# Seven products for eight in more blocks of a gated first layer, with a compact linear-attention state and a reordered start

**Profile.** One profiled execution on the slowest core, in us unless ns is written; L12 is line 12 of the kernel. 1 busy time (PEld: TensorE's weight loads), 2 busy tenths in 40 slices (PEclk: granted clock), 3 DMA queues, 4 the chain that ended last, 5 costly groups with the idle time before them and its releaser, 6 DMA issues.

```text
span 2393.8 us, 31577 instructions; the slowest of 8 cores (2390.2 to 2393.8 us)
## 1 busy us (share of the span) xinstructions
PE 2350.3 (98%) x11360; PEld 1076.3 (45%) x11360; DVE 954.5 (40%) x1321; ACT 663.1 (28%) x1098; POOL 239.1 (10%) x462
## 2 busy tenths in 40 slices
PE   6999999999999999999999999999999999999998
PEld 3444444444444444444444444444444444444443
DVE  5467842222243222227544777322222522222253
ACT  4787211111111111112326851111111111111110
POOL 1111100000000000000011111000000000000000
PEclk9999999999999999999999999999999999999999
DMA  7345965555554545557963469545455555555576
GB/s 145 56 75 87 155 138 88 88 89 88 87 88 85 88 85 89 86 90 143 192 116 61 74 105 166 115 80 91 85 89 88 89 88 88 89 88 88 86 133 133
DMA packets 84965, 239.11 MB, mean 100 GB/s; under 512 B 9424, under 2 KB 9552, under 8 KB 84304
## 3 DMA queue, kind: packets, MB, share of 16 engines
q0 software_dynamic: 63936, 195.06, 49.2%
q1 hardware_dynamic: 20880, 42.03, 7.2%
HBM read 415.32 MB, written 16.78 MB: 181 GB/s over the span
## 4 chain that ended last, share of the span: by engine, by line
PE 94%; DVE 2%; issue 1%; ACT 1%; DMA 1%; SPq 0%; DVEq 0%; ACTq 0%
PE pX L898 41%; PE pZ L898 20%; PE pu L701 10%; PE pY L898 10%; PE pu L742 5%; PE pG L794 3%; DMA xin<-x 1%; PE pG L803 1%; PE pH L890 1%; PE pG L890 1%; PE pT_x L663 0%; DVE xn_tile L992 0%; PE pH L865 0%; PE pH L874 0%; ACT L1472 0%
## 5 line engine op out<-in xcount | busy, mean ns | idle before, releaser
L898 PE MATMUL pX<-region,ring 128*128 128x512 bf16 x4608 | 1030.3, 379 | 0.0
L898 PEld LDWEIGHTS pX<-region,ring 128*128 128x128 bf16 x4608 | 450.7, 98 | 542.5
L898 PE MATMUL pZ<-region,ring 128*128 128x512 bf16 x2304 | 520.8, 379 | 0.5 <-DVE ring L1249 0.5
L898 PEld LDWEIGHTS pZ<-region,ring 128*128 128x128 bf16 x2304 | 225.3, 98 | 272.0 <-issue 0.6
L1287 DVE TENSOR_TENSOR ring<-ring,ring 128x2048 bf16<-128x2048 bf16 x72 | 88.2, 1225 | 588.5 <-PE pY L898 588.5
L898 PE MATMUL pY<-region,ring 128*128 128x512 bf16 x1152 | 260.4, 379 | 0.0
L1272 DVE TENSOR_TENSOR ring<-ring,ring 128x2048 bf16<-128x2048 bf16 x72 | 88.2, 1225 | 385.7 <-PE pX L898 385.7
L898 PEld LDWEIGHTS pY<-region,ring 128*128 128x128 bf16 x1152 | 112.7, 98 | 135.7
L701 PE MATMUL pu<-xn,w1b 128*128 128x512 bf16 x576 | 139.2, 385 | 2.2 <-DVE xn L1007 2.2
L584 POOL DMA_DIRECT2D ring<-h2t x128 | 67.5, 530 | 706.0 <-PE pX L898 549.0
L701 PE MATMUL pu<-xn,w2b 128*128 128x512 bf16 x576 | 137.7, 382 | 0.0
(11 more groups left out here) (134 smaller groups left out, 1793.1 us busy)
## 6 DMA issues: line engine op xcount, KB each, us to landing
ring<-h1t POOLq DMA_DIRECT2D x128, 512.0 KB, 7.0
ring<-h2t POOLq DMA_DIRECT2D x128, 512.0 KB, 6.9
w1b<-w1t POOLq DMA_DIRECT2D x64, 256.0 KB, 5.4
w2b<-w2t POOLq DMA_DIRECT2D x64, 256.0 KB, 6.3
ring<-w3t POOLq DMA_DIRECT2D x32, 512.0 KB, 10.7
xin<-x SPq DMA_DIRECT2D x16, 512.0 KB, 9.3
xf_t<-xf SPq DMA_DIRECT2D x32, 256.0 KB, 6.1
res<-xf_t SPq DMA_DIRECT2D x32, 256.0 KB, 10.5
```

Of the source, the lines that this page charges most:

```text
L898: op = pe.matmul(bank[:, :], w[:, kc * 128:(kc + 1) * 128], region[b][:, kc * 512:(kc + 1) * 512], start=(start and kc == 0), stop=True, s ...
```

**Timings so far.**

| what | value |
| --- | --- |
| time, median of 3 runs | 2398.97 us (2396.8 to 2795.78) |
| the profiled execution | 2395.41 us |
| its span, slowest core | 2393.8 us |
| cores' spans | 2390.2 to 2393.8 us |
| granted TensorE clock, every core | 0.997 or 0.998 of full |
| PE busy | 2350.3 us (98%), 11360 products |
| DVE busy | 954.5 us (40%) |
| ACT busy | 663.1 us (28%) |
| POOL busy | 239.1 us (10%) |
| DMA | 239.11 MB, mean 100 GB/s |

**Computes.**

```python
xn = _layernorm(x)
# attention: normalises xn again, then q, k, v and alpha = sigmoid(. @ Wa + ba), k normalised per head
def step(S, inp):
    q_t, k_t, v_t, a_t = inp
    S = a_t[..., None] * S + k_t[..., None] * v_t[..., None, :]
    o_t = jnp.einsum('bhji,bhj->bhi', S, q_t)
    return (S, o_t)
attn = outs @ Wo + xn
# feed-forward: _tlin(x, w, s) = einsum('bsi,oi->bso', x, w) * s
h = silu(_tlin(xn, w1_w, w1_s)) * _tlin(xn, w2_w, w2_s)      # 1024 -> 4096, "U"
h = gelu(_tlin(h, h1_w, h1_s))                               # 4096 -> 4096
h = gelu(_tlin(h, h2_w, h2_s))                               # 4096 -> 4096
out = x + attn + _tlin(h, w3_w, w3_s)                        # 4096 -> 1024
```

**Modification.**

- U's blocks by seven products are 6 to 23 in the first half and 2 to 23 in the second, instead of 6 to 19 in both.
- The state becomes one tile of 128x256 with a 64-wide column block for each pair of heads. Its update is two operations over all heads, and the products that make and read it are halves of 64x64.
- `o_sb` takes the place of the queries (region 6), `wo` that of the masked scores (region 7, whose layout changes), and `wo` is loaded after the fourth state chunk. Region 9 keeps the `tx` sums until block 23 is done.
- `T4` of the first layer, which shares region 6, is made in the layer's pair 0 instead of in the slots.
- At the start the copies of the transposed tiles move from VectorE to ScalarE, the second norm's scalars are worked out once for all tiles, and the order of the steps and the loads changes.
- Of the last four stores each waits for its own result instead of for all four.

```diff
-W_FIRST, W_END = 6, 20
+W_FIRST, W_END = (6, 2), 24
...
-TX_AT = (4, 5, 6, 7)
+TX_AT = ((4, 5, 6, 7), (0, 1, 2, 3))
...
-        S_bf = [sb(f"Sbf{p}", [128, 128], BF16) for p in range(NIC)]
+        S_bf = sb("S_bf", [128, NIC * 64], BF16)
...
+                    one = h == 1 and c == LAYER_PAIRS[2] - 1
+                    for n, q in enumerate((0, 3, 1, 2)):
                         i = 4 * c + q
+                        sp.wait_ge(ve_out, N_W * h + 4 * c + (n + 1 if one else 4))
...
-            gp.wait_ge(x_ld[3], 16)
+            gp.wait_ge(x_ld[1], 16)
             load_u(0, 0)
-            gp.wait_ge(x_ld[5], 16)
+            gp.wait_ge(x_ld[4], 16)
             load_u(0, 1)
-            gp.wait_ge(x_ld[7], 16)
+            gp.wait_ge(x_ld[6], 16)
             load_u(0, 2)
...
-                    if i - 3 == W_END - 1:
+                    if i == 23:
+                        gp.wait_ge(pe_o, NCH * h + 4)
                         gp.dma_start(out=wo[:, :], in_=wo_d.rearrange("q c o -> q (c o)")).then_inc(wo_ld, 16)
...
                         for p in range(NIC):
-                            v0 = n * DI + p * 128
-                            pe.matmul(kv_bank[:, p * 128:(p + 1) * 128], ktm[p][:, n * 128:(n + 1) * 128],
-                                      v_tm[:, v0:v0 + 128], start=True, stop=True, skip_group_check=True)
+                            for b in (0, 64):
+                                v0, k0 = n * DI + p * 128 + b, n * 128 + b
+                                pe.matmul(kv_bank[b:b + 64, p * 64:(p + 1) * 64], ktm[p][:, k0:k0 + 64],
+                                          v_tm[:, v0:v0 + 64], start=(p == 0), stop=True,
+                                          tile_position=(0, b), skip_group_check=True)
...
-                            op = pe.matmul(o_bank[:, p * CHUNK:(p + 1) * CHUNK], S_bf[p][:, :],
-                                           q_sb[p][:, n * CHUNK:(n + 1) * CHUNK],
-                                           start=False, stop=True, skip_group_check=True)
+                            for b in (0, 64):
+                                op = pe.matmul(o_bank[b:b + 64, p * CHUNK:(p + 1) * CHUNK],
+                                               S_bf[b:b + 64, p * 64:(p + 1) * 64],
+                                               q_sb[p][b:b + 64, n * CHUNK:(n + 1) * CHUNK],
+                                               start=False, stop=True, tile_position=(b, b),
+                                               skip_group_check=True)
...
             def ln():
                 ln_stats(0)
                 ln_stats(1)
-                for tt in range(NT128):
-                    ln_scale(tt)
-                    if tt + 2 < NT128:
-                        ln_stats(tt + 2)
-                    xn_back(tt)
...
+                ln_scale(0)
+                ln_stats(2)
+                ln_scale(1)
+                ln_stats(3)
+                ln_scale(2)
+                ln_scale(3)
+                for tt in range(4, NT128):
+                    ln_stats(tt)
+                    if tt > 4:
+                        ln_scale(tt - 1)
+                ln_scale(NT128 - 1)
+                ln_var2()
...
+                    if 0 <= k - SC_AT - 1 < NCH:
...
+                        ve.tensor_tensor(S_dec[:, :].rearrange("q (p i) -> q p i", i=64),
+                                         S_bf[:, :].rearrange("q (p i) -> q p i", i=64),
+                                         cend[:, n:NIC * NCH:NCH].unsqueeze(2).broadcast_to([128, NIC, 64]),
+                                         ALU.mult).then_inc(ve_sd, 1)
+                        ve.wait_ge(ve_sd, e + 1)
+                        ve.tensor_tensor(S_bf[:, :], pG[n % 2][:, 0:NIC * 64], S_dec[:, :],
+                                         ALU.add).then_inc(ve_s, 1)
...
-                        if st and c == 0:
-                            ve.wait_ge(ac_g, 4 * (NHC * h + LAYER_OFF[st]))
+                        if c == 0:
+                            if st:
+                                ve.wait_ge(ac_g, 4 * (NHC * h + LAYER_OFF[st]))
+                            else:
+                                ve.wait_ge(pe_wo, N_W * (h + 1))
                             for q in range(NPC):
                                 act_sum(h, st, "T4", q)
...
+            def xn_back0(g):
+                ac.wait_ge(pe_tx, g + 1)
+                ac.copy(tile_cols(xn, g), pT_xn[ln_bank(g)][:, :]).then_inc(ac_xe, 1)
```

More of the change, by code:

```diff
@@ L93, with in_blocks, by_blocks, block_no @@
 U_ORDER = [i // 2 + NKC * (i % 2) for i in range(NHC)]
-U_UNIT = [(i, ti) for ti in range(NTT) for i in range(3)]
-U_UNIT += [(i, ti) for i in range(3, NHC) for ti in range(NTT)]
-W_FIRST, W_END = 6, 20
[L103 to L123, removed]
-TX_AT = (4, 5, 6, 7)
+U_UNIT = [[(i, ti) for ti in range(NTT) for i in range(3)], [(i, ti) for i in range(3) for ti in range(NTT)]]
+U_UNIT = [u + [(i, ti) for i in range(3, NHC) for ti in range(NTT)] for u in U_UNIT]
+W_FIRST, W_END = (6, 2), 24
+W_INDEX = []
+for _h in range(2):
+    _order = [(i - (name == "P4"), name) for i in range(W_FIRST[_h], W_END + 1)
+              for name in ("P1", "P5", "P4", "P6", "P3", "P2", "P7")]
+    _order = [(i, name) for i, name in _order if W_FIRST[_h] <= i < W_END]
+    W_INDEX.append({step: n + 1 for n, step in enumerate(_order)})
+def in_blocks(h, i):
+    return W_FIRST[h] <= i < W_END
+def by_blocks(h, k):
+    return in_blocks(h, k // 2)
+def block_no(h, i):
+    return (W_END - W_FIRST[0]) * h + i - W_FIRST[h]
+def w_count(h, i, name):
+    return len(W_INDEX[0]) * h + W_INDEX[h][i, name]
+def w_all(h):
+    return sum(len(x) for x in W_INDEX[:h + 1])
+def u_all(h):
+    return sum(N_U - 2 * (W_END - W_FIRST[x]) for x in range(h + 1))
+def u_count(h, k):
+    return u_all(h - 1) + (k if k < 2 * W_FIRST[h] else k - 2 * (W_END - W_FIRST[h])) + 1
+def u_done(h, i):
+    return u_count(h, max(k for k, u in enumerate(U_UNIT[h]) if u[0] == i))
+TX_AT = ((4, 5, 6, 7), (0, 1, 2, 3))
 EARLY = 3
@@ L219, in build_program @@
         ve_xe = sem("ve_xe")
+        ac_xe = sem("ac_xe")
+        ac_r1 = sem("ac_r1")
+        ve_r1 = sem("ve_r1")
         ac_x2 = sem("ac_x2")
@@ L255, in build_program @@
         pe_o = sem("pe_o")
+        ve_sd = sem("ve_sd")
         ve_s = sem("ve_s")
@@ L299, in build_program @@
         ban, gam, bet, s1c, s2c, hs1c, hs2c, s3c = (col[name] for name, _ in CONSTS)
-        S_bf = [sb(f"Sbf{p}", [128, 128], BF16) for p in range(NIC)]
+        S_bf = sb("S_bf", [128, NIC * 64], BF16)
         stats = [sb(f"stats{i}", [128, 12], F32) for i in range(3)]
-        mvcol = [sb(f"mvcol{i}", [128, 8], F32) for i in range(NT128)]
+        mvall = sb("mvall", [128, NT128 * 8], F32)
+        mvcol = [mvall[:, 8 * i:8 * i + 8] for i in range(NT128)]
         cc = sb("cc", [128, 2], F32)
-        cend = [sb(f"cend{p}", [128, NCH], F32) for p in range(NIC)]
+        cend = sb("cend", [128, NIC * NCH], F32)
         ring_base = top
@@ L351, in build_program @@
         cinv = [sb(f"cinvp_s{i}", [128, TH], BF16) for i in range(2)]
+        S_dec_at = top
         k2 = [sb(f"k2p_s{i}", [128, TH], BF16) for i in range(2)]
+        top = S_dec_at
+        S_dec = sb("S_dec", [128, NIC * 64], F32)
         top = region_at[6]
@@ L355, in build_program @@
         ktm = [sb(f"ktm_q{p}", [128, NCH * 128], BF16) for p in range(NIC)]
+        top = region_at[6]
+        o_sb = sb("o_sb", [128, NIC * TH], BF16)
         top = region_at[7]
-        pm = [sb(f"pm_q{p}", [128, NCH * 2 * CHUNK], BF16) for p in range(NIC)]
-        top = region_at[9]
-        o_sb = sb("o_sb", [128, NIC * TH], BF16)
+        pm = sb("pm", [128, NCH * NIC * 2 * CHUNK], BF16)
+        top = region_at[7]
         wo = sb("wo", [128, NIC * D], BF16)
@@ L551, in load_u @@
             def load_u(h, i):
-                if i - 3 in U_DONE:
-                    gp.wait_ge(pe_u, N_S * h + U_DONE[i - 3])
+                if i >= 3 and in_blocks(h, i - 3):
+                    gp.wait_ge(pe_wu, w_count(h, i - 3, "P4"))
                 elif i >= 3:
-                    gp.wait_ge(pe_wu, N_WP * h + W_INDEX[i - 3, "P4"])
+                    gp.wait_ge(pe_u, u_done(h, i - 3))
                 gp.dma_start(out=w1b[3 * h + i % 3][:, :], in_=w1_d[U_ORDER[i]].rearrange("p c o -> p (c o)")
@@ L595, in gpsimd_program @@
             done(gp.memset(e2[:, :], 0.0))
-            for p in range(NIC):
-                done(gp.memset(S_bf[p][:, :], 0.0))
+            done(gp.memset(S_bf[:, :], 0.0))
             done(gp.affine_select(out=mask2[:, :], in_=mask2[:, :], compare_op=ALU.is_ge,
@@ L645, in turn_xn @@
                 pe.wait_ge(ve_sc, g + 1)
[L646 to L649, removed]
+                if g > NT128:
+                    pe.wait_ge(ve_xe, g - NT128)
+                elif 2 <= g < NT128:
+                    pe.wait_ge(ac_xe, g - 1)
                 for dc in range(NDC):
@@ L761, in u_second @@
                 i = k // 2
```

(118 more changed lines are left out.)

59 lines of the change are left out of this document (29 added, 30 removed).

**Forecast.** TensorE was taken as the limit, busy 98% of the span. Gains of 10.3 (products), 8 (start) and 2 (stores) less 1 (state products), about 19 us, off 2398.97 and slightly less for the median gave 2378 us, range 2370 to 2387.

**Outcome.** The edit saved 0.59% of the run time.

| kernel | undisturbed runs, median us | ratio to before | 95% interval |
| --- | --- | --- | --- |
| before | 2396.81 | | |
| changed | 2382.58 | 0.9941 | 0.9927 to 0.9955 |

The kernel became 0.6% faster, about 14 us. A second series of the same two kernels gave 0.9941 again (0.9926 to 0.9956). The ratios and the medians here leave out executions in which a die ran at a lower clock.

The account below looks back on a forecast made before the run.

Parts of the forecast that it names:

- The products, 10.3 us: U's converted blocks: 28 products instead of 32, 48 fewer at 0.215 us each, 10.3 us gained, all on TensorE's path.
- The start, 8 us: Kernel start: VectorE's turn per tile shrinks, so U's fourth unit begins near 36 us instead of 44.13; 8 us gained, an estimate.
- The last stores, 2 us: Kernel end: three of the four last stores are sent earlier instead of all together; an estimated 2 us gained.
- The state products, 1 us more: State chunks: products double in number, but halves in different columns begin together, so only 1 us is added.
- wo's load: Load of wo, 13.6 us: issued near 242 us, used near 262 instead of 265.5, so it should just hide.
- T4 in pair 0: First layer's T4, moved into pair 0: has six products of cover; no time was added for it.
- The way in which it could have been slower: Half-sized state products singly, 0.8 us more per each of 16 chunks; wo up to 5 us late per half; about 2410 us.

**Why the prediction was right, and which step was mis-sized.**

The main cause of the measured outcome: the start, the products left out and the last stores gain about 19 us on the median core, and the slowest core gives some 5 us of it back, because in the second half the weights of U's block 3 land late behind the 1 MB load of `wv`. With `wv`'s load cut in two, the second part issued after block 4's weights, the kernel took 0.9921 of the time before instead of 0.9941, and all cores came from the begin of U to the first projection in 36.6 to 36.8 us instead of 36.6 to 43.4.

Forecast were 2378 us and a gain of 19 us; measured were 2382.6 us, 14 us less than before. Point by point:

- **The products, 10.3 us: the step that was mis-sized.** The forecast put 48 products at 0.215 us each "all on TensorE's path". On the median core the first half kept nearly all of its 3.45 us (255.8 to 252.7 us from the first projection to the layers). In the second half a core without the wait gained 5.0 of 6.9 us (1167.3 to 1162.3 us from the begin of U to the last product); 1.1 us of the rest is a wait for ScalarE, below. On the slowest core of the traced execution the second half lost 1.8 us instead: the stretch of the early blocks took 43.4 us, where it took 36.6 us on a core without the wait and 41.4 us before, with 3.8 us of waits, and products after them at half clock. So the products gave 8.1 us on a core without the wait and 1.3 us on that one. With all blocks as they were the kernel took 0.9961 of the time before; so the conversions gave 5 us as the change stands (0.9961 to 0.9941). From 0.9961 to the 0.9921 with `wv` cut in two it is 10 us, of which up to 2 us are not the products': with all blocks as they were, the two slowest cores also waited for block 3's weights (1.7 and 1.9 us).
- **The queue: what the forecast left out.** To do the early blocks by seven products, the second half's first units had to change their order, so block 3's weights are asked for on GpSimd's queue 13.0 us behind `wv` instead of 19.9, and needed 19.4 us after U's begin instead of 20.7. Before they landed in 4.4 to 5.8 us, after in 8.0 to 14.2 us, and in 5.6 to 10.1 us once half of `wv` came later. On every core and in every run they landed after the `wv` load ahead of them. The Trainium skill, page "DMA: Bandwidth & Descriptors", section "Two DMAs through the same engine are not ordered", says that within one queue of a DMA engine descriptors start in order, though a later one can complete before an earlier one has finished writing; the order of landing here agrees with a start in order. `wv` alone does not decide which core waits: it took 21.2 us on a core that did not wait and 18.7 us on one that did. What else delayed them there stays open.
- **The start, 8 us: right, though it was a bare estimate.** U's fourth unit was forecast near 36 us and began at 35.33 on the slowest core. The median core reached the first projection at 70.3 instead of 78.3 us. The 25.4 us of waits that the forecast put at the start held 4.8 us of the first half's last layer. With the start of before put back, and `wv`'s load cut in two in both kernels, the time was 0.9951 instead of 0.9921 of before: 7 us. Put back in the changed kernel alone it cost only 3 to 4 us (0.9956 against 0.9941, with intervals that overlap), and in the traced execution of it the later waits were smaller. Why they were is not settled; two executions of the changed kernel itself differ there too (4.0 and 2.7 us of waits for input tiles in the mean of the cores). One thought, not tried, is that cores which reach their loads at more different times (74.8 to 78.9 us at the first projection, against 69.6 to 71.9) disturb each other less.
- **The last stores, 2 us: too low.** From the last product to the end it was 6.4 to 8.6 us, and is 4.0 to 4.3: 3.4 us in the median.
- **The state products, 1 us more: about nothing.** From the begin of a state chunk's first products to the next product of U it was 228.91 to 229.81 us, and is 228.16 to 228.97, with 0.1 us of idle time ahead of it. The eight 64x64 halves that read the state took 0.41 us together, as the four full products had (0.40 us), and the eight that make it 0.32 us, where four took 0.39. The Trainium skill, page "TensorEngine Tiling (Array Packing)", section "Key Properties", says that tiles operate independently; these rows agree.
- **wo's load: hidden, as forecast**, but the issue did not move as forecast (235.0 us before, 235.1 after, and not near 242), while the use came down to 251.9 us and not to 262; it lands near 248.4, so it is hidden by some 3 us.
- **T4 in pair 0** cost nothing that shows: TensorE waited for it on no core.
- **The way in which it could have been slower** (state products one at a time, `wo` late) did not come. What came was a third load, one that the change doesn't touch, ahead of weights that it does.

The sum for the median of the cores, without the late weights: 8.1 (start) + 3.1 and 5.0 (products of the two halves) + 3.4 (stores) - 0.4 (layers of the first half, with the waits for input tiles) = 19.2 us. The forecast's sum was right there, in part by luck: the products gave 2 us less than forecast, and the stores and the state products together gave as much more. The metric is the slowest core.

**What to carry to other kernels.**

Fewer products use up weights faster, and a new order of the work moves the moment at which a buffer is free for its next load: before a saving on TensorE is counted in full, look at each buffer's time from issue to landing and at what lies ahead of it in its queue, in the stretch that changes. A large load that is needed late can be issued behind the small ones that are needed soon, or be cut, which took 0.2% off the time here. When each core works alone and the slowest counts, compare the spans of all cores: a change can gain 20 us on one and 10 us on another.

**What the runs showed of the hardware.**

- The time from issue to landing of one 256 KB weight load, asked for 13.0 us behind a 1 MB load on the same queue, was 8.0 us on one core and 14.2 us on another in one execution; which core was late changed from run to run.
- Waits of 2.5 and 1.3 us on TensorE cost nearly 7 us: after them four products took 1.91 instead of 1.03 us, and the granted clock was 0.50 for 5 us. With all blocks as before, one wait of 1.9 us in the same place was followed by products at full speed. A wait of 2.0 us at the start was followed by products at full speed on core 0 (sixteen in 3.45 us), and one of 2.5 us there on core 3 by slow ones (eight in 2.7 us).
- ScalarE loaded a table of 1.28 us at each change between `Silu` and `Exp`. With a block by seven products next to the attention's gate, `Silu` (L1478) comes between two `Exp` (L1536); core 0 after, in its second half:
```profile
1246.55 1.28 ACT L1478 ACT_TABLE_LOAD   x1
...
1254.18 1.28 ACT L1536 ACT_TABLE_LOAD   x1
...
1256.31 1.89 PE L834 MATMUL pG<-xn,wp 128*128 128x512 bf16 x8 [1.09 <-ACT tscp_s L1536]
```
In the second half TensorE waited twice 1.1 us for the gate's exponential instead of once, 2.2 us in all; with the early blocks plain it was 1.1 us again.
